# The first weight chunk issued from ScalarE's queue, the first chunk of x first on SyncE's

**Profiler page.** The page is one execution under the profiler, slowest core; times in us unless marked ns, Lnnn a source line. Parts: engine busy times, 40 slices in busy tenths (PEclk is TensorE's granted clock), DMA queues, the critical chain, the costliest instruction groups (busy, mean ns, idle before and its releaser), DMA issues.

```text
span 121.2 us, 1785 instructions; the slowest of 8 cores (120.1 to 121.2 us)
## 1 busy us (share of the span) xinstructions
PE 108.9 (90%) x638; PEld 100.3 (83%) x638; DVE 88.1 (73%) x228; ACT 64.0 (53%) x132; POOL 10.3 (8%) x25
## 2 busy tenths in 40 slices
PE   5299999999999999999999999999999999999100
PEld 4277888999888889999888889999999999998000
DVE  0439459827989779798878553368698979997971
ACT  4134464224673639475633366273853246699940
POOL 3000000000002010000002200000022000422330
PEclk9999999999999999999999999999999999999975
DMA  3999999975000000002920000000000000003153
GB/s 61 227 252 354 270 358 314 268 157 93 10 0 3 0 0 5 0 3 65 365 89 0 5 0 0 0 0 0 5 0 0 0 3 5 0 7 123 56 204 130
DMA packets 4184, 10.40 MB, mean 86 GB/s; under 512 B 592, under 2 KB 2128, under 8 KB 4176
## 3 DMA queue, kind: packets, MB, share of 16 engines
q1 hardware_dynamic: 4176, 10.29, 28.4%
HBM read 8.72 MB, written 1.57 MB: 85 GB/s over the span
## 4 chain that ended last, share of the span: by engine, by line
PE 88%; DVE 3%; DMA 3%; issue 1%; POOL 1%; ACT 0%; POOLq 0%; SPq 0%; DVEq 0%
PE tile L335 17%; PE tile L336 17%; PE tile L337 17%; PE tile L357 7%; PE u_bank L335 5%; PE u_bank L336 5%; PE u_bank L337 5%; DMA x_in<-x_feat_dram 3%; PE c_bank L467 2%; PE c_bank L461 2%; PE c_bank L464 2%; PE tile L478 2%; PE c_bank L335 2%; PE c_bank L336 2%; PE c_bank L337 2%
## 5 line engine op out<-in xcount | busy, mean ns | idle before, releaser
L336 PE MATMUL tile<-ht_lo,w_hi 128*128 128x512 f32 (+1 forms) x72 | 24.3, 338 | 0.0
L335 PE MATMUL tile<-ht_hi,w_hi 128*128 128x512 f32 (+1 forms) x72 | 24.3, 337 | 0.0
L337 PE MATMUL tile<-ht_hi,w_lo 128*128 128x512 f32 (+1 forms) x72 | 24.2, 337 | 0.0
L335 PE MATMUL tile<-w_hi,ht_hi 128*128 128x384 f32 x48 | 16.5, 343 | 0.0
L337 PE MATMUL tile<-w_hi,ht_lo 128*128 128x384 f32 x48 | 16.1, 336 | 0.0
L336 PE MATMUL tile<-w_lo,ht_hi 128*128 128x384 f32 x48 | 16.1, 335 | 0.0
L337 PEld LDWEIGHTS tile<-ht_hi,w_lo 128*128 128x128 f32 x72 | 13.6, 190 | 1.5
L335 PEld LDWEIGHTS tile<-ht_hi,w_hi 128*128 128x128 f32 x72 | 13.6, 189 | 1.2
L336 PEld LDWEIGHTS tile<-ht_lo,w_hi 128*128 128x128 f32 x72 | 13.6, 190 | 1.1
L335 PE MATMUL u_bank<-m_hi,ht_hi 128*128 128x256 f32 x48 | 13.8, 288 | 0.0
L599 ACT ACTIVATE m_hi<-tile 128x512 fp32r<-128x512 f32 x15 | 8.7, 595 | 9.4 <-PE tile L337 7.8
(11 more groups left out here) (100 smaller groups left out, 220.7 us busy)
## 6 DMA issues: line engine op xcount, KB each, us to landing
residual<-x_tok_dram SPq DMA_DIRECT2D x2, 768.0 KB, 6.6
z<-w_feat_dram SPq DMA_DIRECT2D x6, 192.0 KB, 6.3
residual<-w_feat_dram SPq DMA_DIRECT2D x2, 576.0 KB, 15.3
out_dram<-residual SPq DMA_DIRECT2D x3, 384.0 KB, 2.4
adj<-adj_pair_dram SPq DMA_DIRECT2D x2, 512.0 KB, 11.8
x_in<-x_feat_dram SPq DMA_DIRECT2D x3, 256.0 KB, 6.1
x_in<-x_feat_dram SPq DMA_DIRECT2D x1, 768.0 KB, 12.6
hlin<-w_feat_dram SPq DMA_DIRECT2D x1, 576.0 KB, 8.3
```

What stands on the lines that cost most here:

```text
L335: nc.tensor.matmul(dst, lhs_hi, rhs_hi, start=first, stop=False)
L336: nc.tensor.matmul(dst, lhs_hi, rhs_lo, start=False, stop=False)
L337: return nc.tensor.matmul(dst, lhs_lo, rhs_hi, start=False, stop=last)
```

**Starting point.**

| | before |
|---|---|
| median of 2 runs | 123.69 us (123.63 to 123.74) |
| the profiled execution's own time | 123.08 us |
| span of the slowest core in it (core 3) | 121.2 us |
| spans of cores 0 to 7 | 121.2, 120.7, 120.6, 121.2, 120.9, 120.7, 120.1, 120.6 us |
| TensorE matmul busy | 108.9 us (90%) |
| VectorE busy | 88.1 us (73%) |
| ScalarE busy | 64.0 us (53%) |
| share of the chain that ended last: PE | 88% |
| the same: DVE, DMA, issue | 3%, 3%, 1% |
| share of the chain: DMA into x_in from x_feat_dram | 3% |
| mean DMA share, 3 to 6 us, core 3 | 0.95 |

**Task.**

```python
for l in range(2):
    m_left  = einsum('bsh,oh->bso', h, W_left[l])
    m_right = einsum('bsh,oh->bso', h, W_right[l])
    u_left  = einsum('bih,bjh->bij', h, m_left) / temper
    u_right = einsum('bih,bjh->bij', h, m_right) / temper
    u = u_left * triu(adj) + u_right * swapaxes(triu(adj, 1), 1, 2)
    e = exp(u) * adj
    attention = e / (sum(e, axis=2) + 1e-10)
    h_lin = einsum('bsh,oh->bso', h, W_lin[l]) + b_lin[l]
    h = relu(layer_norm(matmul(attention, h_lin), ln_a[l], ln_b[l]))
out = layernorm(x + h)
```

**Modification.**

`raw_w[0][LEFT][:, 0]`, the first chunk (192 KB) of the left weights of layer 0, is issued by ScalarE ahead of its first operation, and no longer by SyncE. SyncE's first load is then x's first chunk (256 KB), and its other loads follow in the order that they had. Semaphores and all that waits on them stay.

```diff
         @block.sync
         def _(sp):
+
             for c in range(HC):
-                sp.dma_start(raw_w[0][LEFT][:, c], w_feat[0, LEFT, :, c]).then_inc(w0_landed[LEFT][c], DMA)
+                if c > 0:
+                    sp.dma_start(raw_w[0][LEFT][:, c], w_feat[0, LEFT, :, c]).then_inc(w0_landed[LEFT][c], DMA)
                 sp.dma_start(x_in[0][:, c], x_feat[0, :, c]).then_inc(x0_landed[c], DMA)
             for c in range(HC):
                 sp.dma_start(raw_w[0][RIGHT][:, c], w_feat[0, RIGHT, :, c]).then_inc(w0_landed[RIGHT][c], DMA)
@@ -666,6 +668,7 @@
+            act.dma_start(raw_w[0][LEFT][:, 0], w_feat[0, LEFT, :, 0]).then_inc(w0_landed[LEFT][0], DMA)
             first_weights_high(LEFT, 0)
             first_weights_high(LEFT, 1)
             first_weights_high(LEFT, 2)
```

**Outcome.** Slower: a run takes 0.6% more time than it did.

| | before | after |
|---|---|---|
| median | 123.31 us (38 runs) | 124.05 us (39 runs) |
| ratio after/before | | 1.006, 95% interval 1.0042 to 1.0077 |
| profiled execution, its slowest core | 121.2 us (cores 0 and 3) | 122.3 us (core 6) |

The change made the kernel slower by 0.74 us, with an interval of 0.52 to 0.95 us (0.0042 and 0.0077 of 123.31). Executions more than 1.5% above the fastest of their kernel are left out of the ratios and span figures (two of 40 after, one of 29 before).

A forecast was written before the change was run, and what follows sets the result against it. The prediction took the kernel as bound by TensorE, busy 90% of the span. It summed 123.69 less 0.2 to 0.43 to 123.4 us, 8 times in 10 within 122.9 to 124.1.

The forecast's parts named there:

- TensorE waits for x, and all of the kernel's later work shifts with its start: In the first 6 us TensorE waits for data; x lands last, and TensorE begins 0.49 us after its cast starts.
- x is issued 0.43 us earlier and so 0.3 to 0.43 us are won at the first matmul: At the start, x's issue moves from 1.16 to 0.73 us; shared DMA engines may lose part, leaving 0.3 to 0.43 us.
- The weights have 1.73 us in hand: On the slowest core the weights had landed by 3.99 us and x at 5.72, so x came last by 1.73 us.
- the rival: At the start, weights issued behind the table load at 2.01 us land at 6.55; 124.5 us, chance of slower 0.01.
- Every later load of SyncE comes earlier by as much, which does no harm as later chunks have slack: In SyncE's queue, every later load moves about 0.43 us earlier; later chunks have slack, and no cost was counted.
- Half of a shift may be lost because the first matmuls run at half rate: At the first matmuls, if the rate rises at the same moment, an earlier start gives back only half, 0.2 us.
- The slower way, an issue behind the table load, for 124.5 us: At ScalarE's start, weights issued at 2.01 us make TensorE start 0.86 us late, 124.5 us; chance of slower 0.01.

**Why the prediction was wrong.**

**The main cause.** The change asks for more data early. SyncE's queue lost its first load, so its next load, 192 KB of the second chunk, was issued at 1.17 us instead of 1.64, while the first weight chunk stood in another queue and so was no longer ahead of it. The chunks for the first matmul then shared the 16 DMA engines with a load that nobody needed before about 9 us. On core 3 of before these engines were busy for 95% of the time from 3 to 6 us already, though they moved only 185 GB/s, against 337 from 9 to 12 us:

```profile
3.00:6.00 3.00, 0.00 (x0) 0.00 (x0) 0.28 (x1) 0.52 (x1) 0.00 (x0) 1.00 0.95 185
...
9.00:12.00 3.00, 3.00 (x13) 2.42 (x12) 2.54 (x6) 1.27 (x4) 0.00 (x0) 1.00 1.00 337
```

(The last three values are granted clock, DMA share and GB/s.) In the mean of eight cores of one execution x gained 0.06 us, the weights came 1.09 us later (4.85 against 3.76), and the first matmul 0.31 us later (5.51 against 5.20). All eight cores waited for the weights. Not all of the 1.09 us is the early demand: with the weights second in one queue they came 0.84 us later, and the kernel lost no time. And of the 0.31 us about 0.13 are the later landing of the last chunk and 0.18 the longer way from the weights to the matmul over ScalarE.

**What shows it.** With the change as it is, but SyncE's whole queue issued 0.42 us later, the time was 0.9989 of before (0.9963 to 1.0015). So the second queue and ScalarE's issue cost nothing measurable; the moments of SyncE's loads do. With the weights issued at 1.16 us from ScalarE the kernel took 1.0109 of before (1.006 to 1.0158); holding SyncE's next loads from 1.17 to 1.58 us in that kernel brought it to 0.9996 (0.997 to 1.0022), with the weights at 4.36 instead of 5.15 us. (The 0.9996 is from a chip whose cores mostly ran at a granted clock near 0.82; cores compared with cores of before at the same clock, 0.82 or 0.98, show no loss either: 132.96 against 133.05 us, 121.04 against 121.06.) In all, the four kernels with 640 KB issued by 1.17 us had the later of their two first chunks at 4.85 to 5.15 us (mean 4.97) and took 1.0038 to 1.0109. Those with 448 KB issued by then (one of them with 3 KB more) had it at 4.33 to 4.95 us (seven executions, mean 4.60), which overlaps a little, and took 0.9989 to 0.9996, except the two in which TensorE was made late: x's cast delayed (1.0026), and SyncE's later loads held until x's first chunk had landed (1.0143). x first in one queue is no harm either (0.9989, 0.996 to 1.0018).

**What stays open in the cause.** With SyncE's later loads held until x's first chunk had landed, nothing else was in flight, and yet the weights came only 0.22 us earlier than with the change (4.63). So early demand does not explain all of the late landing. The three kernels that issued both first chunks in the same moment (the change, that one, and the one with x from ScalarE and the weights from SyncE) had moved 0.31 to 0.34 MB by 3.4 us in the mean, the others 0.38 to 0.41. Issuing two large loads at once may thus begin slower; it was not tested alone. It is not needed for a loss: with ScalarE's load at 0.97 us, between two issues of SyncE, the weights came at 4.87 us and the kernel took 1.0038 (1.0008 to 1.0068).

The Trainium skill, "DMA: Bandwidth & Descriptors", section "Issuing engines are not separate DMA queues", says that loads from different issuers run on the same 16 engines, interleaved, and that issuing from several saves only the issuing time. The trace agrees: on one core of the kernel with the weights at 1.16 us, ScalarE's queue moved 0.15 MB and SyncE's 0.14 MB in the same microsecond. Here even the saved issuing time did harm, as it went to loads that were not urgent.

**Point by point.**

- *TensorE waits for x, and all of the kernel's later work shifts with its start:* right. From the first matmul with the right weights to the end a core took 107.1 us before and after.
- *x is issued 0.43 us earlier and so 0.3 to 0.43 us are won at the first matmul:* this step failed. The issue moved; x's cast moved by 0.06 us, and the first matmul came 0.31 us later. The prediction named the shared engines and took too little off for them. The 124.05 us lie within its range of 122.9 to 124.1 only because the range was wide enough for a loss; a gain of 0.2 to 0.43 us was forecast, and 0.74 us were lost.
- *The weights have 1.73 us in hand:* also failed. That was the margin of the slowest core. The mean of the eight was 0.96 us (4.72 less 3.76), and the weights lost 1.09 us. A price for the weights' lost first place was in the rival and not in the sum. Behind them stands the longer way over ScalarE, 0.66 us from the start of the rounding to the matmul, against 0.49 us from x's cast.
- *Every later load of SyncE comes earlier by as much, which does no harm as later chunks have slack:* it was read as neutral and is the main cause. That later chunks have slack held: their being early brought nothing. What it missed is what they take from the first chunks.
- *Half of a shift may be lost because the first matmuls run at half rate:* not decided. With x's cast delayed by 0.34 us the kernel took 0.32 us more (1.0026, 1.0006 to 1.0047, which is 0.07 to 0.58 us); half of the shift would be 0.17.
- *The slower way, an issue behind the table load, for 124.5 us:* the direction and nearly the size came (124.05 us), by another mechanism. The load was issued at 0.73 us, ahead of the table load, which moved to 1.15.

**The rest of the loss.** A first matmul that is about 0.3 us later is worth some 0.3 of the 0.74 us, by the middle value for the delayed cast (0.07 to 0.58). The remainder goes with the spread of the cores, which the delayed cast left as it was (0.58 us). Between a set of 28 executions before (median 123.57 us) and 38 after (124.05 us), timed apart, the mean span rose by 0.18 us and the slowest of eight by 0.47 us, as the standard deviation went from 0.60 to 0.79 us. The kernels with 640 KB asked for early have 0.65 to 0.99 us, those with 448 KB 0.49 to 0.62 us, but for the one in which later chunks came too late (0.87). Why early demand spreads the cores was not tested. Part of any spread is the moment at which TensorE's matmuls go from half to full rate: the slowest cores of the two profiled executions began their first matmul 0.09 us apart, reached full rate within the matmuls that began at 8.93 us (before) and at 11.56 us (after), and were 1.02 us apart at the first matmul of the second projection. Whether the change moves that moment is not shown.

**What to carry to other kernels.**

Where the DMA engines are the limit at the start, the issue time of a load isn't its landing time: count what else is asked for before it lands, in every queue, and keep what isn't urgent behind what is. A second queue takes the order away from exactly the loads that it separates, and the slot that it frees in the first lets everything behind move up. Take the slack of a load from all cores rather than from the slowest, and count the way from the load to the matmul as well as the landing. With eight cores watch the spread, since the slowest one is the time.

**What was not expected of the hardware.**

Neighbouring cores share out the loss unevenly. In the profiled execution after, the first matmuls of cores 0 and 1, 2 and 3, 4 and 5, 6 and 7 lay 0.83, 0.98, 0.54 and 1.17 us apart (before 0.13, 1.49, 0.63 and 0.12). Over 38 executions the spans within these pairs correlate at -0.40, -0.69, -0.58 and -0.55: where one is late, its neighbour is early. Before (28 executions) it was -0.16, 0.04, -0.42 and -0.12. What each core had moved is in the same direction, here for cores 6 and 7 of after from 1.4 to 3.4 us:

```profile
DMA packets 171, 0.31 MB, mean 153 GB/s; under 512 B 3, under 2 KB 77, under 8 KB 171
...
DMA packets 208, 0.37 MB, mean 186 GB/s; under 512 B 4, under 2 KB 95, under 8 KB 208
```

The Trainium skill, "HBM Reference", section "Specifications (TRN2)", says that the two cores of a pair share the bandwidth of their memory. The negative correlations agree with that; no run here loaded one core of a pair alone.

The granted clock stands at 1.00 in the records from 0 to 15.6 us of core 3 before, while three matmuls took 1.48 us at first and 0.84 us later on: half of the rate, which would be 1.2 against 2.4 GHz, without a trace in the record. In that stretch the rate has to be read from the matmuls.
